# Attention with a quantised feed-forward: the numerators of the first seven steps leave PSUM through ScalarE

### What is the reference?

```
xn = layernorm(x)                                # x: 8 x 2048 x 1024
q, k, v = xn@Wq.T, xn@Wk.T, xn@Wv.T              # 16 heads of 64
a = softmax((q@k.T) / 8 * pmask)                 # pmask: 1 or sigmoid(w), by blocks of positions
s = a @ v
quantize(W) = clip(round(W / (mean|W| + 1e-5)), -1, 1)
f = relu(xn @ quantize(W1).T + b1) @ quantize(W2).T + b2     # 1024 -> 4096 -> 1024
out = x + s * silu(f)
```

### What does the change do?

For steps 0 to 6 the copy of the numerators is an activation on ScalarE, issued between the two exponentials of the second group of the step that follows (g = 9, 17, ..., 57). Steps 7 to 31 keep the copy on VectorE. The two readers of the event, TensorE's next use of bank 4 and VectorE's product with the reciprocal of the denominators, wait on the semaphore that belongs to the step.

```
+NACT = 7
+    def wait_numerators(e, itp):
+        if itp < NACT:
+            e.wait_ge(a_n, itp + 1)
+        else:
+            e.wait_ge(v_n, itp - NACT + 1)
...
 def pv(r, g):
                 if j == 0 and itp >= 1:
-                    e.wait_ge(v_n, itp)
+                    wait_numerators(e, itp - 1)
...
 scalar_program:
+        def numerators(itp):
+            e.wait_ge(p_pv, (itp + 1) * KC)
+            if itp >= 2:
+                e.wait_ge(v_s, itp - 1)
+            e.activation(out=un[itp % 2][:], in_=bank(4), func=AF.Copy).then_inc(a_n, 1)
...
                 exps(0, g)
+                if g % 8 == 1 and 1 <= g // 8 <= NACT:
+                    numerators(g // 8 - 1)
                 if den_at(g) is not None:
                     ln_den(den_at(g))
                 exps(1, g)
...
 vector_program:
         def attended(itp):
-            e.wait_ge(v_n, itp + 1)
+            wait_numerators(e, itp)
...
-            if g >= 9 and g % 8 == 1:
+            if g > 8 * NACT + 1 and g % 8 == 1:
                 numerators(g // 8 - 1)
```

More of the change, by code:

```diff
@@ L291, in build_nc @@
     a_sg, a_lnv, a_rs, a_xn, a_v = sem("a_sg"), sem("a_lnv"), sem("a_rs"), sem("a_xn"), sem("a_v")
-    a_exp, a_ln, a_rc, a_u = sem("a_exp"), sem("a_ln"), sem("a_rc"), sem("a_u")
+    a_exp, a_n, a_ln, a_rc, a_u = sem("a_exp"), sem("a_n"), sem("a_ln"), sem("a_rc"), sem("a_u")
     v_c, v_sg, v_st, v_mv, v_xh = sem("v_c"), sem("v_sg"), sem("v_st"), sem("v_mv"), sem("v_xh")
@@ L561, in last_den @@
             if k == 0:
-                e.wait_ge(v_n, NITP)
+                wait_numerators(e, NITP - 1)
                 e.wait_ge(v_q, n + 2)
```

### What does the profiler show before the change?

One profiled execution on the slowest core, in us unless ns is written; L12 is line 12 of the kernel. 1 busy time (PEld: TensorE's weight loads), 2 busy tenths in 40 slices (PEclk: granted clock), 3 DMA queues, 4 the chain that ended last, 5 costly groups with the idle time before them and its releaser, 6 DMA issues.

```text
span 948.9 us, 34454 instructions; the slowest of 8 cores (943.0 to 948.9 us)
## 1 busy us (share of the span) xinstructions
PE 897.5 (95%) x13428; PEld 558.8 (59%) x13428; DVE 743.5 (78%) x1077; ACT 657.9 (69%) x777; POOL 27.4 (3%) x54
## 2 busy tenths in 40 slices
PE   2899887999899999999999999999999999999997
PEld 1447565665466666666666666666666665444443
DVE  3859889999778888877777888788777888632677
ACT  2568666887687877788888778778888875133322
POOL 0000000000000000000000000000000000100500
PEclk9999899999999999999999999999999999999999
DMA  9488795655221121111111211211101111531794
GB/s 211 149 216 264 221 295 148 224 184 183 72 58 48 46 48 47 47 37 35 48 47 36 58 47 47 47 47 46 37 25 47 47 47 47 162 128 67 198 326 165
DMA packets 30716, 100.84 MB, mean 106 GB/s; under 512 B 3680, under 2 KB 3680, under 8 KB 30304
## 3 DMA queue, kind: packets, MB, share of 16 engines
q1 hardware_dynamic: 20800, 75.56, 23.9%
q0 software_dynamic: 5152, 14.68, 7.3%
q10 hardware_dynamic: 4608, 8.39, 2.4%
HBM read 96.52 MB, written 8.39 MB: 111 GB/s over the span
## 4 chain that ended last, share of the span: by engine, by line
PE 84%; DVE 7%; issue 4%; DMA 2%; ACT 1%; DVEq 0%; SPq 0%; ACTq 0%
PE PS L375 43%; PE PS L366 15%; PE PS L506 12%; PE PS L531 11%; DVE arena L817 3%; DMA arena<-xP 2%; PE PS L551 2%; PE PS L462 1%; DVE arena L862 1%; DVE arena L757 1%; ACT arena L684 1%; PE PS L424 1%; DVE arena L769 0%; DVE arena L788 0%; PE PS L453 0%
## 5 line engine op out<-in xcount | busy, mean ns | idle before, releaser
L375 PE MATMUL PS<-arena 64*64 64x512 bf16 x8128 | 691.4, 379 | 10.2 <-DVE arena L788 2.8
L684 ACT ACTIVATE arena<-PS 128x1024 bf16<-128x1024 f32 x512 | 512.9, 1023 | 107.4 <-PE PS L506 102.5
L375 PEld LDWEIGHTS PS<-arena 64*64 64x64 bf16 x8128 | 403.5, 107 | 143.8 <-issue 21.7
L531 PE MATMUL PS<-arena 64*64 64x512 bf16 x2048 | 316.5, 379 | 12.7 <-DVE arena L844 9.5
L506 PE MATMUL PS<-arena 64*64 64x512 bf16 x2048 | 303.7, 378 | 0.2
L862 DVE TENSOR_TENSOR arena<-arena 128x1024 bf16<-128x1024 bf16 x256 | 174.6, 683 | 24.7 <-ACT arena L684 24.7
L531 PEld LDWEIGHTS PS<-arena 64*64 64x64 bf16 x2048 | 125.2, 107 | 54.1 <-issue 25.3
L506 PEld LDWEIGHTS PS<-arena 64*64 64x64 bf16 x2048 | 120.5, 106 | 53.3 <-issue 28.7
L366 PE MATMUL PS<-arena 128*128 128x512 bf16 x656 | 147.8, 379 | 0.0
L366 PEld LDWEIGHTS PS<-arena 128*128 128x128 bf16 x656 | 64.0, 98 | 77.7 <-issue 0.8
L869 DVE TENSOR_TENSOR arena<-arena 128x1024 bf16<-128x1024 bf16 x128 | 88.6, 692 | 13.4
(11 more groups left out here) (49 smaller groups left out, 375.6 us busy)
## 6 DMA issues: line engine op xcount, KB each, us to landing
arena<-w1b SPq DMA_DIRECT2D x16, 1024.0 KB, 6.5
arena<-w2b SPq DMA_DIRECT2D x16, 1024.0 KB, 5.6
arena<-w1b SPq DMA_DIRECT2D x32, 512.0 KB, 4.1
arena<-w2b SPq DMA_DIRECT2D x32, 512.0 KB, 3.3
arena<-xP SPq DMA_DIRECT2D x16, 512.0 KB, 4.4
arena<-xT POOLq DMA_DIRECT2D x32, 256.0 KB, 10.1
outT<-arena ACTq DMA_DIRECT2D x32, 256.0 KB, 4.2
arena<-wvb POOLq DMA_DIRECT2D x2, 1024.0 KB, 14.4
```

The lines of the kernel that those rows point to most:

```text
L375: mm = e.matmul(bank(BANK[u])[64 * m:64 * m + 64, :], stationary[c][rows, 64 * m:64 * m + 64], moving[c][rows, :], start=(r == 0 and c == ...
L531: mm = e.matmul(bank(4)[64 * hh:64 * hh + 64, :], vt[rows, col:col + 64], pt[g % PR][rows, 1024 * k + 512 * hh:1024 * k + 512 * hh + 512], ...
L684: e.activation(out=pt[g % PR].rearrange("p (k h c) -> p k h c", k=2, h=2)[:, :, r, :], in_=PS[:, 1024 * r:1024 * r + 1024].rearrange("p (k ...
```

### How long did it take before?

| | before |
|---|---|
| median of three runs | 952.13 us (950.94 to 953.14) |
| profiled execution, slowest core | 950.57 us, its span 948.9 us |
| TensorE busy | 897.5 us (95%) |
| VectorE busy | 743.5 us (78%) |
| ScalarE busy | 657.9 us (69%) |
| chain that ended last | 84% TensorE, 7% VectorE, 1% ScalarE |

### What was expected?

VectorE's in-order queue was taken to bound the quantisation stretch, TensorE the stretch from 350 us. A floor of 4.1 us, raised a little for VectorE's idle time, gave 5.5 us gained: 946.6 us, range 941.5 to 951.0.

### Did it help?

Faster: a run takes 0.79% less time than it did.

| | time | against the kernel before, 95% interval |
|---|---|---|
| before | 952.13 us (950.94 to 953.14) | |
| after | 944.28 us (943.70 to 945.67) | 0.9921 [0.9896, 0.9946] |
| after, a second time, beside its own runs of before (951.58 us) | 944.11 us | 0.9928 [0.9913, 0.9943] |

What follows compares the result with a forecast made beforehand.

Steps and rivals of the forecast that it cites:

- The direction: Whole kernel: faster by over 0.2% with chance 0.78, within 0.2% 0.13, slower 0.09.
- the place: Quantisation stretch, about 80 to 260 us: VectorE is the tight engine, and its copy of the numerators couples two late queues.
- The floor: Quantisation stretch: six copies of 0.69 us taken from VectorE count, 4.1 us gained.
- the seventh copy: At 257.5 us, after the crowded part of the quantisation stretch, so its 0.69 us was not counted.
- The ceiling: Quantisation stretch: TensorE's 9.5 us of waits for the copy, part returning at the quantiser or the Q and K copies.
- VectorE's idle time: Ahead of the copies VectorE stands 6.2 us idle until TensorE ends the numerators; its going lifts the forecast a little above the floor.
- ScalarE's wait for the numerators as nearly free: At the moved copies: almost no added wait on ScalarE, since the second half's scores follow the numerators in TensorE's order.
- The way in which the change was to become slower: Each copy between two exponentials delays the second and the scores behind it: 4.2 us lost, about 955 us; slower had chance 0.09.

### Why was the prediction right?

The forecast was a gain of 5.5 us; the change took the kernel from 952.13 to 944.28 us, and a second time 7 us off. The direction, the place and the range held. The parts of the sum did not have the sizes that it gave them; one was too high and another was missing, and that 5.5 us came out as near as it did is in part luck.

**The main cause.** The change removes two costs of one queue. TensorE no longer waits for VectorE to free PSUM bank 4, and VectorE no longer stands for the end of the numerators and copies them. With ScalarE freeing the bank but VectorE keeping its old load (a sum as long as the copy in its place) and its old wait, the kernel was 2.5 us faster than before (ratio 0.9974); with only the wait dropped as well, 4.4 us (0.9954 and, again, 0.9955); with only the load dropped as well, 5.4 us (0.9943); with both dropped, which is the change, 7.5 and 6.9 us (0.9921 and 0.9928). From the other side, the kernel before with as much load taken from VectorE elsewhere and the copies left where they were gained 3.0 us (0.9968), of which a part is that its copies came earlier (TensorE's waits for them fell from 9.5 to 7.5 us). So the release is worth about 2.5 us, the load about 3 us and the wait 1.5 to 2 us. By these ratios the wait alone is at the edge of the intervals. The mean span of the eight cores, with standard errors of 0.2 to 0.4 us, sets the parts clear of the noise: 946.7 and 946.6 us before (two sets of runs), 944.5 us with only the release early, 941.6 us with the wait dropped as well, 940.9 us with the load dropped instead, 939.1 us with the change. By it the release is worth 2.2 us, the load 2.5 to 3.6 us and the wait 1.8 to 2.9 us, more for whichever of the last two goes first.

**Two phases.** The lead is how much earlier than in the kernel before the logarithm of a step's denominators starts, the median of the cores. In the first three steps the release is nearly everything. Whenever ScalarE freed the bank, the kernel led by 4.9 to 5.7 us at the third step, whatever VectorE had to do; with the load alone taken away it led by 2.3 us. These are the steps in which TensorE had waited 9.5 us in three waits for the copy. In the next four steps VectorE's load and wait decide: with both kept the lead fell back to 2.9 us, and with both gone it grew to 6.0 to 6.8 us. After that TensorE is busy for 99.8 of 100 us, and the lead stays to the end.

**The floor: six copies taken from VectorE, 4.1 us.** Too high. 4.8 us of VectorE's time, all seven copies, were worth about 3 us; in the first three steps the load kept cost only 0.3 to 0.8 us of the lead. This term was over-sized. The forecast also left the seventh copy out of the sum, as coming after the crowded part; in the seventh step the lead grew by another 0.7 to 1.2 us, but by 1.6 us with the load kept, so this is not shown to be the copy.

**The ceiling: 9.5 us of TensorE's waits for the copy, of which a part comes back under another line.** Right, and seen, though at another line than the quantiser or the Q and K copies that it named: the matmuls of the denominators waited 4.5 us for VectorE's sums in the kernel after, in the same three steps, and had not waited for VectorE before. The lead fell by a further 1.4 to 1.9 us in the fourth step wherever ScalarE freed the bank; TensorE's idle time there rose from 0.6 us to 1.6 to 2.0 us (mean of the cores), in the change under "issue", for which the profile names no engine, so its cause stays open. But the forecast then set nothing for the release itself in its sum, only 4.1 us of load and 1.4 us for VectorE's idle time. The release is worth 2.5 us more; with the load at 3 instead of 4.1 us, this is how 5.5 became 7 to 8 us.

**The clock was not in the sum.** In the kernel before TensorE stood 3.0 us at the first of the three waits, and when it went on, the granted clock was 0.50, the lower of its two levels (1.2 of 2.4 GHz). On all eight cores a stretch at 0.50 followed the first of these waits and the second, and on one core the third; in the kernel after, one core fell to it at the first place, one at the second and three at the third. Busy time by stretch, kernel before, core 0 (TensorE's busy time and its matmuls first; the granted clock is the third number from the right):

```profile
96.00:100.00 4.00, 0.98 (x13) 0.31 (x17) 4.00 (x6) 0.71 (x1) 0.00 (x0) 0.80 0.94 252
100.00:104.00 4.00, 4.00 (x44) 2.08 (x40) 3.90 (x5) 2.11 (x3) 0.00 (x0) 0.50 0.76 291
104.00:108.00 4.00, 4.00 (x68) 2.18 (x59) 1.71 (x3) 2.30 (x3) 0.00 (x0) 0.85 0.96 287
```

The same stretches of the kernel after, core 0:

```profile
96.00:100.00 4.00, 3.71 (x63) 2.13 (x58) 3.95 (x5) 3.50 (x6) 0.00 (x0) 1.00 0.80 276
100.00:104.00 4.00, 4.00 (x70) 2.16 (x66) 3.94 (x5) 3.14 (x5) 0.00 (x0) 1.00 0.73 253
104.00:108.00 4.00, 3.95 (x72) 2.38 (x65) 3.90 (x5) 3.95 (x6) 0.00 (x0) 1.00 0.93 294
```

In 100 to 104 us a TensorE that was busy all the time put through 44 matmuls before and 70 after. The slow scores then came late to ScalarE and its exponentials late to VectorE, which stood idle in its turn, timeline of the kernel before, core 0:

```profile
102.26 2.34 DVE L817 TENSOR_REDUCE arena<-arena 128x1 f32<-128x1024 f32 x2
...
105.70 1.02 ACT L684 ACTIVATE arena<-PS 128x1024 bf16<-128x1024 f32 x1 [1.78 <-PE PS L506]
...
106.89 0.69 DVE L862 TENSOR_TENSOR arena<-arena 128x1024 bf16<-128x1024 bf16 x1 [2.29 <-ACT arena L684]
```

So the wait for the copy cost more than its own length: VectorE, the engine that was late, lost 2.29 us there. From 80 to 262 us the mean granted clock of the eight cores was 0.966 before and 0.988 after, which is (0.988 - 0.966) x 182 = 4.0 us of TensorE at full clock, an upper bound, since some of the time at 0.50 fell on waits. It was nearly as high with only the load gone (0.985) and with only the release early (0.989).

How much is clock and how much is waiting can be read from TensorE itself. From the first exponential to the seventh step it runs the same 2774 matmuls in every kernel. They kept it busy for 167.9 us before and for 165.7 and 166.4 us after (two profiles, mean of the cores), 1.5 to 2.2 us less, and it stood 21.8 us before and 16.8 and 16.6 us after, 5 us less. With only the release early it was busy 166.4 us and stood 20.0 us; with only the load gone 165.5 and 20.6 us. Means of eight cores have standard errors of 0.2 to 0.8 us here. So the same matmuls going through faster gave 1.4 to 2.4 us in every kernel, whichever part was removed; with only the release early that is not much less than the 1.8 us that TensorE stood less. What sets the change above the other kernels is less standing.

**ScalarE's wait for the numerators as nearly free.** Right: 0.1 us of idle time ahead of its seven copies of 603 ns, since the second half's scores come behind the numerators in TensorE's order. The way in which the change was to become slower was a second exponential held back by each copy. In the kernel after, at the place of the third wait, it was held back by 0.40 us (it began at 148.69 us, its scores had ended at 148.29 us), but no loss of the size forecast, 4.2 us, came of it: with VectorE's load and wait kept, the copies on ScalarE still left the kernel 2.5 us faster.

The Trainium skill says ("PSUM — Partial Sum Buffer", section "Engine vs sequencer instructions") that the queues of ScalarE and VectorE are strictly first in, first out. The trace agrees: in the kernel before, the copy that TensorE stood for began at 157.09 us, right behind two quantiser passes and a sum, 3.7 us after the products that it copies had ended (153.36 us). The Trainium skill also says ("Perfetto Trace Analysis", section "Optimizing Scalar/DVE Operations") that with a saturated VectorE it may make sense to give work to ScalarE; here that relief was worth about 3 us of the 7 to 8, and the rest came from the earlier release and from the wait that VectorE no longer has.

### What carries over to other kernels?

A copy that frees a PSUM bank belongs on an engine that gets to it soon after its input is ready; read the wait of TensorE for that copy, and what stands ahead of it in its engine's order. (Here ScalarE had both the shorter queue at that point and the lower busy share, so these runs do not tell the two apart.) Moving an instruction changes three things, its engine's load, that engine's wait for the input, and the time of the release, and each can be put back alone: a dead instruction of the same length, a bare wait, or a shorter neighbour. A wait that is won is not yet time won: follow the lead step by step, and look for where the next line meets the same late queue. And compare TensorE's busy time over the same matmuls: a wait can cost more than its length when the clock falls with it.

### What was not expected of the hardware?

A stop of TensorE of 3.0 us was followed by 4 us at a granted clock of 0.50, with 44 matmuls instead of 70; on core 0 the third wait, of 3.39 us, was not followed by a lower clock. On ScalarE the copy of 128 x 512 from PSUM to bf16 took 0.60 us against 0.69 us on VectorE.
